# Keys and queries of the own group normed one by one, with two smaller reorderings, in an eight-core transformer kernel

## What was changed

Three edits. The own group's keys and queries are turned, squared, summed, raised and scaled separately, with steps of their own on every engine. In the product of the expert layer with `w2` the order of the three becomes high x high, low weight x high, high weight x low. The convolutions of groups 0 to 2 rotate over three banks (the third is the one that later holds the turned queries); the own group's still use two.

```diff
@@ -66,12 +66,13 @@
         self.eng.wait_ge(self.sem, self.mark(ins))
-def three_products(pe_nc, out, left, right, start=True, stop=True, skip=False):
+def three_products(pe_nc, out, left, right, start=True, stop=True, skip=False, low_last=False):
     (lh, ll), (rh, rl) = left, right
-    for n, (a, b) in enumerate(((lh, rh), (lh, rl), (ll, rh))):
+    order = ((lh, rh), (ll, rh), (lh, rl)) if low_last else ((lh, rh), (lh, rl), (ll, rh))
+    for n, (a, b) in enumerate(order):
         ins = pe_nc.tensor.matmul(out, a, b, start=(start and n == 0), stop=(stop and n == 2),
                                   skip_group_check=skip)
     return ins
@@ -1074,7 +1075,8 @@
                         pe.wait_ge(y_used, n - 1)
                     cols = slice(c * D, (c + 1) * D)
                     ins = three_products(nc, psum[:, YB[n % 2], :], (w2h[e % DEPTH][:, cols], w2l[e % DEPTH][:, cols]),
-                                         (hh[:, n % 2, c, :], hl[:, n % 2, c, :]), start=(c == 0), stop=(c == FC - 1))
+                                         (hh[:, n % 2, c, :], hl[:, n % 2, c, :]), start=(c == 0), stop=(c == FC - 1),
+                                         low_last=True)
                     if c == FC - 1:
                         ins.then_inc(y_ready, 1)
@@ -1379,7 +1381,8 @@
             "h_ready ht_ready high_ready low_ready hT_ready halo_ready conv_ready s2_ready "
             "gate_ready gate_done ab_ready ab_done keys_turned values_turned sq2_ready v_used ss2_ready "
             "rq_ready k_used").split())
-        CONVB, TB, AB, GATE, QB, KB, VB = (1, 0), 2, 3, (2, 3), 4, 5, (6, 7)
+        TB, AB, GATE, QB, KB, VB = 2, 3, (2, 3), 4, 5, (6, 7)
+        CONVB = (1, 0, QB) * (GROUPS - 1) + (1, 0, 1, 0)
         K, V, Q = 0, 1, 3
         OWN = OWN_GROUP
@@ -1397,9 +1400,15 @@
             return psum[:, TB if g else first.bank, :]
-        def normed(g):
-
-            return slice(0, 32) if g == OWN else slice(16, 32)
+        NORMS = [(g, K) for g in range(GROUPS)] + [(OWN, Q)]
+        def norm_at(g, c):
+            return NORMS.index((g, c)) + 1
+        def columns_of(c):
+            return slice(16, 32) if c == K else slice(0, 16)
         decays = Decays(sb, sem, nc, psum, M, TB)
@@ -1447,23 +1456,20 @@
                     v.tensor_scalar(parts(g)[:, :, 0:CONV - 1], parts(g - 1)[:, :, GW:GW + CONV - 1].bitcast(F32),
                                     M.keep[:, g:g + 1], None, ALU.mult).then_inc(halo_ready, 1)
-                def sums(g):
-
-                    dve.wait_ge(sq2_ready, g + 1)
-                    v.tensor_reduce(ss2[:, normed(g)], sq2[:].rearrange("p a (n k) -> p (a n) k", k=KD)[:, normed(g)], AX.X, ALU.add)\
+                def sums(g, c=K):
+                    dve.wait_ge(sq2_ready, norm_at(g, c))
+                    v.tensor_reduce(ss2[:, columns_of(c)], sq2[:, int(c == K), :].rearrange("p (n k) -> p n k", k=KD), AX.X, ALU.add)\
                         .then_inc(ss2_ready, 1)
-                def norm(g):
-
-                    dve.wait_ge(rq_ready, g * 3 + 3)
-                    for n, dst, first_tile in ((0, M.q, OWN_FROM), (1, M.k, 0)):
-                        if n == 0 and g != OWN:
-                            continue
-                        ins = v.tensor_tensor(
-                            dst[:, g * GT - first_tile:(g + 1) * GT - first_tile, :].rearrange("p t (h k) -> p (t h) k", k=KD),
-                            psum[:, KB if n else QB, :].rearrange("p (n k) -> p n k", k=KD),
-                            rq[:, n * 16:(n + 1) * 16].unsqueeze(2).to_broadcast([P, 16, KD]), ALU.mult)
-                    ins.then_inc(k_used, 1)
+                def norm(g, c=K):
+                    dve.wait_ge(rq_ready, norm_at(g, c) * 3)
+                    dst, tile, bank = (M.k, g * GT, KB) if c == K else (M.q, g * GT - OWN_FROM, QB)
+                    v.tensor_tensor(
+                        dst[:, tile:tile + GT, :].rearrange("p t (h k) -> p (t h) k", k=KD),
+                        psum[:, bank, :].rearrange("p (n k) -> p n k", k=KD),
+                        rq[:, columns_of(c)].unsqueeze(2).to_broadcast([P, 16, KD]), ALU.mult).then_inc(k_used, 1)
                 def all_ab():
@@ -1494,12 +1500,14 @@
                 norm(2)
                 decays.vector_series(dve, chain)
                 decays.vector_terms(chain, (15, 13, 11))
+                sums(OWN)
                 decays.vector_terms(chain, (9, 7, 5, 3))
                 decays.vector_terms(chain, (1,))
                 decays.vector_second(dve, chain)
-                sums(OWN)
+                sums(OWN, Q)
+                norm(OWN)
+                norm(OWN, Q)
                 decays.vector_last(dve, chain)
-                norm(OWN)
             @block.gpsimd
             def _(pool):
@@ -1519,15 +1527,16 @@
                     link(g_.tensor_scalar(ms[:, part], ss[:, part], 1.0 / D, RMS_EPS, ALU.mult, ALU.add))
                     g_.tensor_tensor(r3[:, part], ms[:, part], power[:, part], ALU.pow).then_inc(r3_ready, 1)
-                def deviations(g):
-
-                    pool.wait_ge(ss2_ready, g + 1)
-                    if g:
-
-                        pool.wait_ge(k_used, g)
-                    which = normed(g)
-                    inverse_root(nc, pool, rq_ready, g * 3, rqt[:, which], ss2[:, which], rq[:, which], 1.0, RMS_EPS, nh32[:, which])
-                    pool.wait_ge(rq_ready, g * 3 + 2)
+                def deviations(g, c=K):
+                    n = norm_at(g, c)
+                    pool.wait_ge(ss2_ready, n)
+                    if 1 < n <= GROUPS:
+                        pool.wait_ge(k_used, n - 1)
+                    which = columns_of(c)
+                    inverse_root(nc, pool, rq_ready, (n - 1) * 3, rqt[:, which], ss2[:, which], rq[:, which], 1.0, RMS_EPS, nh32[:, which])
+                    pool.wait_ge(rq_ready, n * 3 - 1)
                     g_.tensor_tensor(rq[:, which], rqt[:, which], fac[:, which], ALU.mult).then_inc(rq_ready, 1)
                 link(g_.memset(nh32[:], -0.5))
@@ -1543,6 +1552,7 @@
                 second_norm(3)
                 deviations(2)
                 deviations(OWN)
+                deviations(OWN, Q)
             @block.scalar
             def _(act):
@@ -1589,7 +1599,7 @@
                         act.wait_ge(values_turned, g)
                     elif g and c == K:
                         act.wait_ge(keys_turned, g)
-                    a_.activation(th[:, c, :], psum[:, CONVB[job(g, c) % 2], :], ACT.Silu).then_inc(s2_ready, 1)
+                    a_.activation(th[:, c, :], psum[:, CONVB[job(g, c)], :], ACT.Silu).then_inc(s2_ready, 1)
                 def gates():
@@ -1598,15 +1608,13 @@
                         a_.activation(M.gate[:, 2 * n:2 * n + 2, :], psum[:, GATE[n], :].rearrange("p (t v) -> p t v", v=VAL),
                                       ACT.Silu).then_inc(gate_done, 1)
-                def squares(g):
-
-                    act.wait_ge(keys_turned, g + 1)
-                    if g:
+                def squares(g, c=K):
+                    act.wait_ge(keys_turned, norm_at(g, c))
+                    if c == K and g:
                         act.wait_ge(ss2_ready, g)
-                    if g == OWN:
-                        a_.activation(sq2[:, 0, :], psum[:, QB, :], ACT.Square)
-                    a_.activation(sq2[:, 1, :], psum[:, KB, :], ACT.Square).then_inc(sq2_ready, 1)
+                    a_.activation(sq2[:, int(c == K), :], psum[:, KB if c == K else QB, :], ACT.Square).then_inc(sq2_ready, 1)
                 def values(g):
@@ -1649,8 +1657,9 @@
                 values(2)
                 silu(OWN, K)
                 silu(OWN, Q)
+                squares(OWN)
                 silu(OWN, V)
-                squares(OWN)
+                squares(OWN, Q)
                 silu(OWN, V + 1)
                 decays.scalar_last(act)
                 values(OWN)
@@ -1671,7 +1680,7 @@
                 def convolve(g, c, part):
                     n = job(g, c)
-                    out, cols = psum[:, CONVB[n % 2], :], slice(c * P, (c + 1) * P)
+                    out, cols = psum[:, CONVB[n], :], slice(c * P, (c + 1) * P)
                     if part == 0:
                         if c == K:
                             pe.wait_ge(halo_ready, g + 1)
@@ -1679,9 +1688,9 @@
                                 pe.wait_ge(high_ready, g)
                         if n == 1:
                             pe.wait_ge(hT_ready, 1)
-                        if n >= 2:
-
-                            pe.wait_ge(s2_ready, n - 1)
+                        if CONVB[n] in CONVB[:n]:
+                            pe.wait_ge(s2_ready, n - CONVB[:n][::-1].index(CONVB[n]))
                         for i in range(CONV):
                             for side in (taps.high, taps.low):
                                 nc.tensor.matmul(out, side[:, i, cols], parts(g)[:, 0, i:i + GW],
@@ -1718,16 +1727,15 @@
```

(20 more changed lines are left out.)

## The program it belongs to

```python
def _l2norm(x):
    return x * jax.lax.rsqrt(jnp.sum(x * x, -1, keepdims=True) + EPS)
...
    q = _causal_conv_silu(h @ Wq, conv_q_w).reshape(b, t, H, Kd)
    k = _causal_conv_silu(h @ Wk, conv_k_w).reshape(b, t, H, Kd)
    v = _causal_conv_silu(h @ Wv, conv_v_w).reshape(b, t, H, Vd)
    q = _l2norm(q) * Kd ** (-0.5)
    k = _l2norm(k)
    g = -jnp.exp(A_log) * jax.nn.softplus(h @ Wa + dt_bias)
...
def body(acc, p):
    w1e, b1e, w2e, b2e, ce = p
    h = jax.nn.relu(xf @ w1e + b1e)
    y = h @ w2e + b2e
    return (acc + y * ce[:, None], None)
```

## Where the time went without the edit

| | before |
|---|---|
| median of 3 runs | 741.28 us (740.59 to 742.65) |
| the profiled execution's own time | 737.95 us |
| its span on the slowest core | 736.2 us |
| TensorE matmul busy | 601.7 us, 82% |
| VectorE busy | 522.7 us, 71% |
| ScalarE busy | 454.5 us, 62% |
| GpSimd busy | 190.8 us, 26% |
| mean granted TensorE clock of the slowest core | 0.899 |

### One profiled run, no edit

One profiled execution on the slowest core, in us unless ns is written; L12 is line 12 of the kernel. 1 busy time (PEld: TensorE's weight loads), 2 busy tenths in 40 slices (PEclk: granted clock), 3 DMA queues, 4 the chain that ended last, 5 costly groups with the idle time before them and its releaser, 6 DMA issues. The chain is left out here.

```text
span 736.2 us, 14694 instructions; the slowest of 8 cores (731.8 to 736.2 us)
## 1 busy us (share of the span) xinstructions
PE 601.7 (82%) x5633; PEld 490.1 (67%) x5633; DVE 522.7 (71%) x1239; ACT 454.5 (62%) x1069; POOL 190.8 (26%) x238
## 2 busy tenths in 40 slices
PE   0795779999986959999999999979966647566896
PEld 0674669989875648777777778767743636445675
DVE  3678857877756787788888787854359992356795
ACT  1264566767632555888878888745557951334894
POOL 0357400000003473134124110246241010023640
PEclk9997989999995885999999999989978565976999
DMA  4080000000000100311001110000000001050111
GB/s 102 18 255 20 1 0 2 0 1 2 0 2 4 58 1 0 119 58 57 32 26 58 58 57 1 1 1 1 0 2 4 5 3 33 4 181 22 45 43 44
DMA packets 22134, 24.30 MB, mean 33 GB/s; under 512 B 3432, under 2 KB 17584, under 8 KB 21040
## 3 DMA queue, kind: packets, MB, share of 16 engines
q1 hardware_dynamic: 19520, 22.53, 9.6%
q10 hardware_dynamic: 2544, 0.83, 0.5%
HBM read 23.01 MB, written 0.34 MB: 32 GB/s over the span
## 5 line engine op out<-in xcount | busy, mean ns | idle before, releaser
L911 DVE TENSOR_TENSOR ffn_hl<-ffn_hf,ffn_hh 128x512 fp32r<-128x512 f32 x160 | 132.4, 865 | 40.8 <-ACT ffn_hh L1028 39.7
L1022 ACT ACTIVATE ffn_hf<-psum,b1T 128x512 f32<-128x512 f32 x160 | 109.0, 688 | 32.8 <-PE psum L75 30.4
L1028 ACT ACTIVATE ffn_hh<-ffn_hf 128x512 fp32r<-128x512 f32 x160 | 95.6, 623 | 0.0
L75 PE MATMUL psum<-ffn_xh,ffn_w1h 128*128 128x512 f32 x152 | 63.1, 415 | 4.6 <-DVE ffn_hl L911 4.5
L75 PE MATMUL psum<-ffn_xh,ffn_w1l 128*128 128x512 f32 x160 | 64.7, 404 | 0.0
L604 DVE TENSOR_TENSOR attn_pTl<-psum,attn_pTh 128x512 fp32r<-128x512 f32 x64 | 42.4, 684 | 30.2 <-ACT attn_pTh L695 30.2
L75 PE MATMUL psum<-ffn_hh,ffn_w2l 128*128 128x512 f32 x160 | 63.1, 394 | 0.0
L75 PE MATMUL psum<-ffn_hh,ffn_w2h 128*128 128x512 f32 x152 | 61.0, 401 | 1.2 <-DVE ffn_hl L911 1.2
L75 PE MATMUL psum<-ffn_xl,ffn_w1h 128*128 128x512 f32 x152 | 60.8, 400 | 0.0
L75 PE MATMUL psum<-ffn_hl,ffn_w2h 128*128 128x512 f32 x152 | 59.5, 391 | 0.0
L695 ACT ACTIVATE attn_pTh<-psum 128x512 fp32r<-128x512 f32 x64 | 36.8, 599 | 30.1 <-PE psum L761 29.6
(11 more groups left out here) (467 smaller groups left out, 1581.2 us busy)
## 6 DMA issues: line engine op xcount, KB each, us to landing
ffn_coef_rows<-coef_scratch SPq DMA_DIRECT2D x8, 1024.0 KB, 4.8
gd_expert_w<-in_L_ffn_w_dram SPq DMA_DIRECT2D x9, 256.0 KB, 7.2
expert_w<-in_L_ffn_w_dram SPq DMA_DIRECT2D x2, 1024.0 KB, 7.9
expert_w<-in_L_ffn_w_dram SPq DMA_DIRECT2D x8, 256.0 KB, 7.2
ffn_coef_rows<-coef_scratch SPq DMA_DIRECT2D x8, 256.0 KB, 3.1
X<-in_x_dram SPq DMA_DIRECT2D x4, 256.0 KB, 6.9
gd_expert_w<-in_L_ffn_w_dram SPq DMA_DIRECT2D x1, 1024.0 KB, 9.4
gd_expert_w<-in_L_ffn_w_dram SPq DMA_DIRECT2D x1, 768.0 KB, 5.9
```

The costliest lines, as they stand in the source:

```text
L75: ins = pe_nc.tensor.matmul(out, a, b, start=(start and n == 0), stop=(stop and n == 2), skip_group_check=skip)
L911: nc.vector.tensor_tensor(hl[:, n % 2, c, :], hf[:, c, :], hh[:, n % 2, c, :].bitcast(F32), ALU.subtract)\
L1022: nc.scalar.activation(hf[:, c, :], psum[:, HB[c], :], ACT.Relu, bias=W.b1T[:, e * FC + c:e * FC + c + 1]).then_inc(hf_ready, 1)
L1028: nc.scalar.activation(hh[:, n % 2, c, :], hf[:, c, :], ACT.Copy).then_inc(hh_ready, 1)
```

## A guess before measuring

The prediction took the end of the stage preparing the delta rule as the bound: late decay sums add 1.8 us, half-rate products some tenths more. It gave 743.3 us, with a range of 741.0 to 745.6.

## Timing with the edit

Run time stayed within half a per cent, up by 0.47%.

| | before | changed |
|---|---|---|
| median of 15 runs each | 741.46 us | 745.83 us |
| ratio, changed to before | | 1.0047, 95% interval 1.003 to 1.0065 |
| profiled execution's own time | 737.95 us | 746.92 us |
| its span on the slowest core | 736.2 us | 745.1 us |
| `delta_inputs`, median of the 8 cores | 62.56 us | 65.68 us |

The change made the kernel slower by 0.47%, 3.5 us, with 2.2 to 4.8 us as the interval; the two medians in the table lie 4.4 us apart, which is inside it. In all tables a stage lasts from its first instruction to the first of the next one on each core, and the last expert layer to its last addition; `delta_inputs` from ScalarE's first copy of the turned rows to VectorE's first step of the scan.

The account below looks back on a forecast made before the run.

Parts of the forecast that it names:

- the split keys wait in VectorE's order: End of the delta-rule preparation: VectorE waits for the keys' squares ahead of the decay terms and is back 4.3 us late.
- TensorE would wait about 2.5 us for the decay sums: Ahead of the last convolution: the decay sums' operand comes at about 540.0, TensorE idles 2.5 us, stage ends 1.8 us later.
- some tenths more: Behind TensorE's idle 2.5 us: products may run at half rate, adding some tenths of a microsecond.
- the powers of keys and queries, taken apart: GpSimd's chain of the norms: two powers cost about the same together; with queries summed promptly it ends about 1 us sooner.
- the third bank and the order of the products bring nothing: Convolutions of groups 1 to 3 and the three products: TensorE's waits there are for other things, so no gain.
- within 0.3%: Whole kernel: chance 0.50 within 0.3%, against 0.08 faster and 0.42 slower by over 0.3%.
- forecast total of 2.0 us: Whole kernel: stage plus 1.8 us, and some tenths for half-rate products, for a predicted 743.3 us.
- the clock term: Products behind TensorE's idle 2.5 us: possible half rate, forecast at some tenths of a microsecond.
- the delay: End of the delta-rule preparation: late decay sums move the stage's end from 546.74 to about 548.5, plus 1.8 us.
- the stated range: Whole kernel: measured time expected between 741.0 and 745.6 us.

## Afterwards

### Why the prediction was right in its way and short in its size

The main cause of the outcome is one VectorE instruction's place. The change puts the sum of the own group's key squares ahead of the last eight decay terms. VectorE waits 3.45 us there for squares that are not made yet, the decay sums' operand comes 4.05 us later than before, TensorE waits 2.7 us for it ahead of the last convolution, and the stage grows from 62.56 to 65.68 us, which is 3.1 of the 3.5 us that the kernel lost (ratio 1.0047, 1.003 to 1.0065). With that one instruction put behind the terms, and all else of the change kept, the stage took 62.05 us. Times below are counted from the scaling of group 2's keys, the last step that comes before the reordered ones in every kernel.

- That the split keys wait in VectorE's order: right. The forecast had VectorE back 4.3 us late; it was 4.0 us late (7.49 us after that scaling instead of 3.48).
- That TensorE would wait about 2.5 us for the decay sums and that the stage would then end 1.8 us later: right in mechanism, 1.5 us on the three cores with the full clock. The operand came 4.05 us late rather than 4.3, and from it to the last decay step it took 8.2 us rather than 8.5, as TensorE had been busy for 0.3 us beyond the old operand's end; against that, VectorE's idle time before the next stage was 1.14 us instead of 0.86.
- That idle time might bring half-rate products, "some tenths more": this is the term that was mis-sized. It was 1.58 us on five of eight cores: from that scaling to the scan's first step they took 22.37 us, the three with the full clock 20.79, the kernel before 19.29. With the split alone in the kernel, all six cores that had the full clock ahead of the wait took 22.37 us. It takes the loss from 1.5 to 3.1 us on the median core. Filling TensorE's wait with ten products that nothing reads brought all eight cores to 20.75 us. The Trainium skill ("TensorE: Matmul & The Clock Gate", What's actually happening) states that "the default state is throttled, and activity releases the throttle"; the filled wait agrees with it.
- That the powers of keys and queries, taken apart, would end their chain about 1 us sooner: right and more. The last scaling ended 16.56 us after that of group 2's keys instead of 18.44, 1.9 us sooner, but the decay steps ended after it, so none of it reached the time. It could reach it only with the sum moved back, and then half a microsecond showed in the stage (62.05 instead of 62.56 us), as the last decay steps now stand behind the queries' scaling.
- That the third bank and the order of the products bring nothing: right. With these two edits alone the way from the scaling of group 2's keys to the scan took 19.28 us (19.29 before) and the expert layers stayed within 0.15 us.
- That the change would most likely stay within 0.3%: too favourable. The forecast total of 2.0 us was 1.5 us below the measured 3.5: the clock term was 1.4 us short, the delay 0.3 us too long, and about 0.4 us of the 3.5 lies outside this stage, which is less than the runs can tell. The measured time lay in the stated range, but the range was wide enough to take in a clock term eight times the size that was forecast, so that is partly luck.

One trap lay in the profiles. In the changed kernel's profiled execution the first expert mixture took 47.1 us instead of 45.9 and attention up to 161.2 instead of 158.5. The mixture ran there at a granted 0.81 for 7 to 15 us. In the profiles of the kernel with the split alone and of the kernel with the sum moved back, the mixture took 45.3 and 46.0 us, so this was the execution and not the change. Of the 9 us between the two spans, less than half is the change's.

### What to carry to other kernels

When one step is split so that a part can run early, place each part in every engine's order by when its input is ready, not by when its result could be useful: a wait placed early in an in-order engine delays all behind it, here a short chain that TensorE needs. And price a new wait of TensorE twice: once as delay, once as what the clock may take from the products behind it. Here a wait of 2.7 us cost 1.5 us by delay and 1.6 us by the clock on five of eight cores. Compare stages core by core before putting a difference of spans down to an edit, and then the whole kernel, since a changed clock can reach into the next stage: with the wait filled, this stage stayed 1.6 us longer than before, while the four fastest cores of an execution ended 0.2 us sooner (-1.5 to 1.6 us).

### What the runs showed of the hardware that was not expected

A wait of 2.7 us was followed by a fall to the half clock on five cores of one execution and six of another, while three cores with the same wait kept the full one; nothing in their instructions differs. The fall came behind this wait, not in it, and the products after it paid: 5.53 us for what took 3.92. With a wait of 6.87 us (the common sum moved up in the kernel before) it came inside the wait: on the slowest core the granted clock was 1.00 from 535.42 to 539.00 us and 0.50 from 539.30 on, and the wait ended at 542.29. There all eight cores ran the last convolution partly at half.

The granted clock also has a level of 0.81 that pairs of cores take by themselves. The windows view of the kernel with the two other edits alone, 493 to 545 us, for cores 0 and 2 (busy us of each engine, then the granted clock):

```profile
core 0: us, PE busy (x) PEld busy (x) DVE busy (x) ACT busy (x) POOL busy (x), PEclk, DMA share, GB/s
493.00:545.00 52.00, 47.69 (x229) 40.58 (x227) 20.87 (x59) 27.55 (x65) 22.76 (x24) 0.81 0.00 0
...
core 2: us, PE busy (x) PEld busy (x) DVE busy (x) ACT busy (x) POOL busy (x), PEclk, DMA share, GB/s
493.00:545.00 52.00, 44.88 (x236) 37.02 (x234) 21.72 (x61) 28.13 (x66) 24.46 (x29) 0.94 0.00 0
```

Cores 0 and 1 were at 0.81 throughout, TensorE busy for 47.7 and 49.3 us, and took 65.4 us for the stage. Cores 2 and 3, of the same die, stood at 0.93 to 0.94, a mean of full and half, and took 62.6 to 62.9. The Trainium skill ("TensorE: Matmul & The Clock Gate", Seeing it yourself) tells of a third state at 13/16 that takes the whole die. The level agrees; that it takes a whole die does not hold in this window, where two of four cores had it.

On GpSimd a power took 2.90 us for 16 columns and 5.43 for 32 in the kernel before, and 2.90 for each half in the changed one (core 1), so both halves together cost 5.8 us: splitting it took 0.4 us more in sum, and the keys' half was over before the queries' began.
